# Attention's row of negated maxima: one DMA from VectorE's column in place of a turn on TensorE, with strided query columns

### Which function is being tuned?

```python
q = (layernorm(x) @ Wq + bq).reshape(1, 512, 16, 32).transpose(0, 2, 1, 3)
k = (ctx @ Wk + bk).reshape(1, 8192, 16, 32).transpose(0, 2, 1, 3)
v = (ctx @ Wv + bv).reshape(1, 8192, 16, 32).transpose(0, 2, 1, 3)
attn = softmax(einsum('bhqd,bhkd->bhqk', q, k) / sqrt(32), axis=-1)
x = x + einsum('bhqk,bhkd->bhqd', attn, v).transpose(0, 2, 1, 3).reshape(1, 512, 512) @ Wo + bo
```

### What was edited?

The four turning products and ScalarE's copy are dropped for every head but the first. VectorE's last reduction of a head writes the negated maximum itself, into a new tile `low` of 128 partitions by 4, and SyncE moves it to the 97th partition of the query stack by one DMA. That DMA reads the tile partition by partition, so that four neighbouring places of the row come from one partition. For this, the pass products take every fourth query as their stationary operand (`t:S:C`) in place of 128 neighbouring ones. SyncE issues the move in each head's loop ahead of the last quarter of the key loads, after the wait for the reduction.

```diff
@@ early_unit (projection stage)
-                pe.matmul(bank[6 + EARLY[n] % 2][:, :], q1[0:3 * HD, 1, t * P:(t + 1) * P],
+                pe.matmul(bank[6 + EARLY[n] % 2][:, :], q1[0:3 * HD, 1, t:S:C],
@@ attend
+        low = sb("low", [P, C], F32R)
-        pool_added = sem("pool_added")
+        pool_added, row_in = sem("pool_added"), sem("row_in")
@@ SyncE
+            def move_row(h, u):
+
+                sp.wait_ge(part_done, PARTS * (h + 1))
+                sp.dma_start(q2[KS:KM, u, :].bitcast(F32), low[:, :].bitcast(F32)).then_inc(row_in, 16)
                     for c in range(LOADS):
+                        if c == LOADS - 1:
+                            move_row(h + 1, 1 - u)
                         sp.wait_ge(score_ready, KT * h + (c + 1) * KT // LOADS)
                         load_keys(h + 2, u, c)
+            move_row(H - 1, 1)
@@ TensorE
-                if n == 5:
-                    pe.wait_ge(turn_copied, h)
-                pe.matmul(pass1[bank_of(u, n)][:, :], q1[0:KS, u, t * P:(t + 1) * P],
+                pe.matmul(pass1[bank_of(u, n)][:, :], q1[0:KS, u, t:S:C],
-            def turn(u, h, beside):
-
-                pe.wait_ge(part_done, PARTS * (h + 1) + (3 if beside else 0))
-                for t in range(C):
-                    m = pe.matmul(pass1[bank_of(1 - u, 2)][0:1, t * P:(t + 1) * P], mx[:, t:t + 1], ident[:, :], start=True, stop=True)
-                m.then_inc(turned, 1)
-                    pe.wait_ge(turn_copied, h + 1)
+                    if first and u == 0:
+                        pe.wait_ge(turn_copied, 1)
+                    else:
+                        pe.wait_ge(row_in, 16 * h)
-                        if k == TURN_AT and not (last and u == 1):
-                            turn(1 - u, h + 1, not last)
@@ VectorE
-                    dve.wait_ge(turned, h)
-                    dve.tensor_reduce(mx[:, :], parts[:, :, :], AX.X, ALU.max).then_inc(part_done, 1)
+                    if not first:
+                        dve.wait_ge(row_in, 16 * (h - 1))
+                    dve.tensor_reduce(low[:, :], parts[:, :, :], AX.X, ALU.max, negate=True).then_inc(part_done, 1)
@@ ScalarE
-            def copy_turn(u, h):
-                act.wait_ge(turned, h + 1)
-                act.activation(q2[KS:KM, u, :], pass1[bank_of(1 - u, 2)][0:1, 0:S], ACT.Copy, scale=-1.0).then_inc(turn_copied, 1)
-                        if k == TURN_AT and not (last and u == 1):
-                            copy_turn(1 - u, h + 1)
```

More of the change, by code:

```diff
@@ L39 @@
 TAIL_AT, TAIL = 2, (14, 15)
-DEN_AT, TURN_AT = 24, 60
+DEN_AT = 24
 UNITS = C * (KEYS // 512)
@@ L725, in _, with unit @@
         def _(dve):
-            def unit(u, h, base, n):
+            def unit(u, h, base, n, first):
                 dve.wait_ge(p1_ready, base + n + 1)
@@ L742, in pair @@
                             if not last or u + d < 2:
-                                unit((u + d) % 2, h + d, ready[d - 1], n)
+                                unit((u + d) % 2, h + d, ready[d - 1], n, first and u == 0)
             pair(0, True, False)
```

### What does the profiler show before the change?

How to read it: one execution, slowest core, us unless ns; L and a number is a source line. 1 busy time by engine, 2 the same in 40 slices (tenths; PEclk the granted TensorE clock), 3 DMA queues, 4 the chain that set the end, 5 groups by cost and what they waited for, 6 DMA issues and landing times. The chain is left out here.

```text
span 1534.8 us, 24423 instructions
## 1 busy us (share of the span) xinstructions
PE 1475.0 (96%) x7820; PEld 917.9 (60%) x7820; DVE 867.6 (57%) x1356; ACT 720.1 (47%) x1292; POOL 815.9 (53%) x207
## 2 busy tenths in 40 slices
PE   7999999999899999999999999999999996989899
PEld 6678888888555555555455555555555432667677
DVE  5343343343677667677777767766767702446442
ACT  4222222222366566566665665655666673431310
POOL 5000000000298789779779779878977984321342
PEclk9999999999999999999999999999999998979999
DMA  8377667666523243242332323324314004120020
GB/s 267 122 221 229 194 181 223 198 184 190 173 50 95 72 102 87 58 116 67 82 91 67 100 74 74 93 73 98 89 58 115 1 1 142 55 83 1 28 82 28
DMA packets 90683, 163.70 MB, mean 107 GB/s; under 512 B 8625, under 2 KB 41649, under 8 KB 83186
## 3 DMA queue, kind: packets, MB, share of 16 engines
q1 hardware_dynamic: 90610, 162.86, 36.6%
HBM read 102.14 MB, written 53.61 MB: 101 GB/s over the span
## 5 line engine op out<-in xcount | busy, mean ns | idle before, releaser
L730 DVE TENSOR_REDUCE parts<-pass 128x1 f32<-128x512 f32 x952 | 586.5, 682 | 235.7 <-PE pass L640 235.0
L769 POOL TENSOR_TENSOR pool_sum<-prob,pool_sum 128x2048 f32<-128x2048 f32 x141 | 646.1, 4582 | 13.6 <-ACT prob L797 0.5
L797 ACT ACTIVATE prob<-score 128x512 f32<-128x512 f32 x992 | 511.9, 610 | 294.1 <-PE score L661 287.0
L661 PE MATMUL score<-q,keys 97*128 97x512 f32 x992 | 411.7, 417 | 4.1 <-PEq L86 2.5
L640 PE MATMUL pass<-keys,q 96*128 96x512 f32 x952 | 396.2, 416 | 1.5 <-DVE parts L730 0.2
L766 POOL TENSOR_TENSOR pool_sum<-prob 128x2048 f32<-128x2048 f32 x16 | 73.4, 4590 | 517.6 <-ACT prob L797 517.6
L661 PEld LDWEIGHTS score<-q,keys 97*128 97x128 f32 x992 | 188.6, 190 | 184.6 <-issue 114.8
L675 PE MATMUL out_ps<-prob,vh 128*32 128x512 f32 x2048 | 259.0, 601 | 3.2 <-ACT prob L797 3.1
L640 PEld LDWEIGHTS pass<-keys,q 96*128 96x128 f32 x952 | 180.5, 190 | 96.6 <-DVE parts L730 73.2
L251 ACT ACTIVATE khi<-proj,bk_sb 128x512 fp32r<-128x512 f32 x64 | 44.1, 690 | 217.3 <-PE proj L401 217.3
L979 POOL TENSOR_TENSOR w_low<-w_raw,w_high 128x2048 fp32r<-128x2048 f32 x13 | 59.6, 4586 | 112.9 <-ACT w_high L1175 112.9
(11 more groups left out here) (196 smaller groups left out, 1323.8 us busy)
## 6 DMA issues: line engine op xcount, KB each, us to landing
keys<-keys_high SPq DMA_DIRECT2D x112, 256.0 KB, 4.7
keys_high<-khi SPq DMA_DIRECT2D x16, 1024.0 KB, 4.4
keys_low<-klo SPq DMA_DIRECT2D x16, 1024.0 KB, 7.8
values<-o_part SPq DMA_DIRECT2D x16, 1024.0 KB, 9.1
vh<-values SPq DMA_DIRECT2D x16, 1024.0 KB, 5.1
o_part<-in_ctxT SPq DMA_DIRECT2D x15, 1024.0 KB, 11.1
keys<-keys_low SPq DMA_DIRECT2D x56, 256.0 KB, 4.2
w_raw<-in_experts SPq DMA_DIRECT2D x8, 1024.0 KB, 5.3
```

The lines of the kernel that those rows point to most:

```text
L661: pe.matmul(score_bank(u, h, k)[:, :], keys[0:KM, u, k * P:(k + 1) * P], q2[0:KM, u, :], start=True, stop=True).then_inc(score_ready, 1)
L730: dve.tensor_reduce(parts[:, n % C, n // C:n // C + 1], pass1[bank_of(u, n)][:, :], AX.X, ALU.max).then_inc(part_done, 1)
L769: pool.tensor_tensor(pool_sum[:, u, :], four(q), pool_sum[:, u, :], ALU.add).then_inc(pool_added, 1)
L797: act.activation(prob[:, k % SLOTS, :], score_bank(u, h, k)[:, :], ACT.Exp, scale=1.0 / math.sqrt(HD)).then_inc(exp_done, 1)
```

### How long did it take before?

| | |
|---|---|
| Time, median of 3 runs (lowest to highest) | 1537.95 us (1537.31 to 1538.24) |
| The profiled execution: its own time, its span | 1536.52 us, 1534.8 us |
| TensorE busy over the span | 1475.0 us (96%) |
| VectorE, ScalarE, GpSimd busy over the span | 867.6, 720.1, 815.9 us |
| 560 to 620 us, within attention: TensorE, VectorE, ScalarE, GpSimd busy | 59.60, 42.99, 37.47, 50.54 us |
| 560 to 620 us: granted clock of TensorE | 1.00 |

### What was predicted before the run?

TensorE was taken to set the pace in the attention stage, so what leaves it there leaves the end: 1537.95 us minus 12.4 us for fifteen turns gave 1525.5 us, range 1519 to 1533 us.

### Did it help?

The edit hardly moved the run time (+0.21%).

The changed kernel takes 1540.64 us (median of 13 runs, 1537.37 to 1542.58) against 1537.79 us for the kernel before in the same runs. The ratio is 1.0021 with a 95% interval of 1.0012 to 1.0030: slower by about 0.2%, small but clear of the noise. The profiled execution is the fastest of these (1537.37 us, span 1535.7 us). From 560 to 620 us the granted clock of TensorE is 1.00 in both kernels, so the clock is not what sets them apart there.

What follows compares the result with a forecast made beforehand.

Steps and rivals of the forecast that it cites:

- The turn leaves TensorE's path and its time is won: Attention stage, TensorE: each of fifteen turns removed saves 0.83 us, its wait for VectorE included, 12.4 us in all.
- ScalarE's copies count for nothing, and the row is there in time by DMA: Dropping ScalarE's fifteen copies gains nothing, since it waits for TensorE; the row's DMA should land before the burst is over.
- the microsecond lost that I feared in the last pair: In the last pair, the passes are gone from the turn's steps, so a microsecond may be lost once.
- It takes 190 ns packed and mostly hides: Weight loads on TensorE: a packed load takes 190 ns, mostly hidden; a stride was thought unlikely to lengthen it.
- a side case with a chance of 16%: Strided load doubles, a fifth of 190 ns shows at some 960 loads: 36 us added, near 1562 us; chance 16%.

### Why was the prediction wrong?

The prediction was 1525.5 us, faster; the kernel became 2.9 us slower. The main cause is the weight load of the pass products. Reading every fourth 4-byte query it takes 310 ns in place of 190, and with the strided columns alone, the turn kept, the kernel took 1552.87 us against 1536.71 us: +16.2 us, which cancels what the turn's removal wins.

- *The turn leaves TensorE's path and its time is won.* Right, and under-sized: I put 0.83 us on each of fifteen turns, 12.4 us. With the turn removed and the loads left packed the kernel took 1521.43 us against 1536.71: 15.3 us, 1.02 us each. I had measured only up to the first product of the burst behind the turn; the turn's last record stood behind that product, and from the burst's first product to the next score it took 2.88 us with that record in the burst and 2.71 us without.
- *ScalarE's copies count for nothing, and the row is there in time by DMA.* Right. The DMA landed in 1.9 us, and the kernel with packed loads won its 15.3 us although it moved the row in 512 pieces of 4 bytes. Nor was the microsecond lost that I feared in the last pair: its turn's stretch and burst took 6.2 us before and take 5.4 us now.
- *"It takes 190 ns packed and mostly hides": the strided load was left out of the sum, as a side case with a chance of 16%.* This is the step that failed. I argued that a load is slow per column already, so a stride would not lengthen it. It did, by 120 ns. As a side case I had doubled the load and let a fifth of the growth show, 36 us; in fact it grew by 63%, to 310 ns, and 18.5 us of 114.3 showed (0.0120 of 1537.8 us, from the ratios to the kernel before of the changed kernel, 1.0021, and of the same kernel with packed loads, 0.9901), so 16%. So the path was named but judged unlikely, and a term that I had put at nothing in the sum measured 18.5 us.
- *What "mostly hides" left unsaid: where it doesn't.* An average over 952 loads hides the one place where nothing covers a load. Between bursts, TensorE runs six steps and VectorE, at 682 ns for a reduction, falls behind, so the last pass products of a stretch wait for a bank, and their load starts only after the wait. In such a stretch the last load starts 2.71 us after the first score in the median of both kernels; the burst follows 0.43 us later with the packed load and 0.55 us later with the strided one. The median of the six-step stretches rose from 3.14 to 3.26 us, and there are 148 of them. Between the changed kernel and the one with packed loads they differ by 17.5 us in all, and 17.0 us of it lie between the last load and the burst.
- *Shown by taking the wait away.* When VectorE's reductions were halved, strided and packed loads gave 1500.46 and 1496.71 us: with the 309 ns load unchanged, the distance shrank from 18.5 to 3.75 us. That distance is not zero; about 0.04 us in each stretch shows without the wait.

The Trainium skill, "SBUF — State Buffer", section "Door 1: The DMA port swizzle", says that SBUF gives full bandwidth when each 16-byte line is hit at least twice, and that every access to a new line pays. The runs agree for this load, but for 7 ns: with neighbours 8 bytes apart, two to a line, it took 197 ns against 190 packed, with 16 bytes, one to a line, 310 ns. The same place reads as if a stride of four fp32 were still free; here it was not, and the measurement decides.

### What carries over to other kernels?

A busy share and a mean tell that an operation is hidden, not where; ask what stands ahead of it at the point where its engine waits, since a load behind a wait is bare at its full length. When a rearrangement makes an operand strided, count the price of the stride at those points, and try the milder one first: here every second query gave the whole gain of a freed TensorE (1521.11 us against 1537.34 before) and every fourth gave none of it (1540.64 us against 1537.79). Ask also what the stride is for: here it only made the row's DMA pieces 16 bytes long, and with pieces of 4 bytes and packed loads the row was in time as well (1521.43 us against 1536.71).

### What did the runs show of the hardware?

- A weight load of 96 partitions by 128 columns of 4 bytes took 190 ns packed, 197 ns with 8 bytes and 310 ns with 16 bytes from one column to the next.
- In the kernel before, loads of one column took 84 ns, of 32 columns 109 ns and of 128 columns 189 ns in the median. An estimate from these: some 83 ns for a load and 0.83 ns for each column, packed; with 16 bytes from one to the next, 309 ns make it 1.77 ns for each. So it was the part for the columns that doubled.
- Beside a running product the 310 ns load cost almost nothing: products still started every 0.23 to 0.24 us at the head of a stretch, as with the packed load. A wait for a bank ahead of a product held its weight load too.
- VectorE, 56% busy, still set the pace at the end of the six-step stretches: with packed loads and no turn, reductions over 256 columns (424 ns) in place of 512 (682 ns) took the kernel from 1521.43 to 1496.71 us.
- The row by DMA within SBUF landed in 1.9 to 2.0 us in the median, whether as 128 pieces of 16 bytes, twice 128 of 8, or four times 128 of 4.
